# Head of the loop over images set at the first slot of an instruction fetch block on every engine

### What does this kernel compute?

```python
def _L0_conv_ref(x, ...):
    h = depthwise_conv_7x7(x, conv_w) + conv_b          # per channel, padding 3
    h = layernorm_over_channels(h) * ln_g + ln_b
    h = gelu(einsum('bhwc,cf->bhwf', h, w1) + b1)       # 96 -> 384
    h = einsum('bhwf,fc->bhwc', h, w2) + b2             # 384 -> 96
    return h * layer_scale + x

def _L1_attn_ref(x, ...):                               # tokens, 96 channels
    h = relu(_bn(einsum('bnc,hc->bnh', x, w1)))         # 96 -> 192
    X = fft(h, axis=1, norm='ortho')
    xr = relu(X.real * rd - X.imag * idg + rb)
    xi = relu(X.imag * rd + X.real * idg + ib)
    y = ifft(xr + 1j * xi, axis=1, norm='ortho').real
    return _bn(einsum('bnh,ch->bnc', y, w2))

def _L1_ffn_ref(x, W1, b1, W2, b2):                     # operands quantized to 8 bits
    return _qlinear(relu(_qlinear(x, W1, b1)), W2, b2)  # 96 -> 384 -> 96

x = _L0_conv_ref(x, ...)
t = to_tokens(x)
t = t + _L1_attn_ref(layernorm(t), ...)
t = t + _L1_ffn_ref(layernorm(t), ...)
return from_tokens(t)
```

### What was edited?

The loop over images is made by a call of the program builder that is told, for each engine, at which slot of an instruction fetch block the head of the loop has to lie: slot 0. The body of the loop, its order and its waits stay as they were.

```diff
@@ -603,7 +603,7 @@
             turn("start", -1)
             turn("first", 0)
             turn("second", 1)
-            with eng.Fori(2, NB - 1) as n:
+            with nc.Fori(2, NB - 1, engines=[eng.engine], head_slot={eng.engine: 0}) as n:
                 turn("steady", n)
             turn("last", NB - 1)
             turn("after", NB)
```

### Where does the old version spend its time?

One profiled execution on the slowest core, in us unless ns is written; L12 is line 12 of the kernel. 1 busy time (PEld: TensorE's weight loads), 2 busy tenths in 40 slices (PEclk: granted clock), 3 DMA queues, 4 the chain that ended last, 5 costly groups with the idle time before them and its releaser, 6 DMA issues.

```text
span 3917.5 us, 82954 instructions
## 1 busy us (share of the span) xinstructions
PE 3715.8 (95%) x21010; PEld 2691.4 (69%) x21010; DVE 2905.6 (74%) x9312; ACT 2459.0 (63%) x5250; POOL 1729.1 (44%) x2439
## 2 busy tenths in 40 slices
PE   4999995999999999999999999999999999999985
PEld 2444442677777777777777777777777777777774
DVE  1333332678888888888888888888888888888875
ACT  2344431467777776777777776777777667777765
POOL 1111125344555545555555555555555555555531
PEclk8999997999999999999999999999999999999996
DMA  6666662345545545455554455554555554455432
GB/s 165 163 163 163 164 172 85 107 130 139 138 137 138 138 137 137 138 138 138 138 138 138 136 136 138 138 137 137 138 138 138 138 138 136 138 138 138 126 107 59
DMA packets 402345, 535.27 MB, mean 137 GB/s; under 512 B 218553, under 2 KB 378793, under 8 KB 382761
## 3 DMA queue, kind: packets, MB, share of 16 engines
q1 hardware_dynamic: 387852, 513.23, 47.6%
q10 hardware_dynamic: 14272, 20.04, 2.1%
HBM read 296.64 MB, written 236.50 MB: 136 GB/s over the span
## 4 chain that ended last, share of the span: by engine, by line
PE 57%; issue 9%; POOL 9%; DVE 6%; DMA 1%; ACT 1%; DVEq 0%; POOLq 0%; SPq 0%; ACTq 0%
PE psum L1033 10%; PE psum L1027 10%; PE psum L1067 8%; POOL h_norm L727 7%; PE psum L1047 5%; PE psum L1096 4%; PE psum L1055 4%; PE psum L1078 3%; PE psum L1119 3%; PE psum L1089 2%; PE psum L1103 2%; PE psum L1077 2%; PE psum L1126 2%; PE psum L1076 2%; PE psum L1039 1%
## 5 line engine op out<-in xcount | busy, mean ns | idle before, releaser
L710 POOL TENSOR_TENSOR scales<-sums,minus_half 112x4 f32<-112x4 f32 (+1 forms) x480 | 638.9, 1333 | 896.8 <-DVE sums L880 812.9
L756 POOL TENSOR_TENSOR both<-plus,minus 128x224 f32<-128x224 f32 (+2 forms) x768 | 464.0, 625 | 735.4 <-DVE minus L946 666.7
L1033 PE MATMUL psum<-hid,w_sb 128*96 128x448 f32 x1344 | 542.1, 539 | 0.1
L1027 PE MATMUL psum<-hn,w_sb 96*128 96x448 f32 x1344 | 539.7, 541 | 0.9 <-ACT hn L777 0.8
L404 PE MATMUL c_psum<-c_xt,c_toeplitz 128*112 128x448 f32 x1152 | 476.2, 551 | 48.7 <-ACT c_xt L346 26.3
L441 DVE TENSOR_SCALAR c_h<-c_psum,c_bias 112x448 f32<-112x448 f32 x192 | 198.9, 1036 | 405.1 <-PE c_psum L404 405.1
L727 POOL TENSOR_SCALAR h_norm<-h,sums,scales 112x96 f32<-112x96 f32 x896 | 466.9, 534 | 0.7 <-PE psum L1020 0.3
L792 ACT ACTIVATE hid<-psum,b_sb 128x448 f32<-128x448 f32 x672 | 411.3, 634 | 85.5 <-PE psum L1027 49.5
L810 ACT ACTIVATE uw<-psum,spec 128x224 f32<-128x224 f32 (+2 forms) x768 | 360.0, 523 | 136.7 <-PE psum L1067 134.0
L1067 PEld LDWEIGHTS psum<-inner_dft,inner 112*128 112x128 f32 x2816 | 367.0, 192 | 60.6 <-issue 50.1
L1027 PEld LDWEIGHTS psum<-hn,w_sb 96*128 96x128 f32 x1344 | 250.4, 190 | 197.7 <-issue 169.9
(11 more groups left out here) (103 smaller groups left out, 6857.7 us busy)
## 6 DMA issues: line engine op xcount, KB each, us to landing
outer_spectrum<-outer SPq DMA_DIRECT2D x224, 336.0 KB
inner<-outer_spectrum SPq DMA_DIRECT2D x32, 1764.0 KB, 11.1
c_xpad<-x SPq DMA_DIRECT2D x96, 392.0 KB, 11.3
h_tokens<-c_h SPq DMA_DIRECT2D x24, 1568.0 KB, 8.4
h<-h_tokens SPq DMA_DIRECT2D x32, 1176.0 KB, 18.2
x_sb<-x SPq DMA_DIRECT2D x32, 1176.0 KB, 7.4
residual_stream<-t SPq DMA_DIRECT2D x224, 168.0 KB, 2.2
inner_inverse<-unmixed SPq DMA_DIRECT2D x224, 168.0 KB, 2.2
```

The lines of the kernel that those rows point to most:

```text
L710: nc.gpsimd.tensor_tensor(scales[which][:, at:at + w], su[:, :, 5], minus_half[:, 0:w], ALU.pow).then_inc(ready.sem, 1)
L756: last = nc.gpsimd.tensor_tensor(both[:, g % 2, kind, 0:w, k * PT // 2:(k + 1) * PT // 2], half(plus), half(minus), ALU.subtract if k else ...
L1027: pe.matmul(bank("M1", c, m, CW, 128), w1_sb[:, m * 128:(m + 1) * 128], hn[:, c * CW:(c + 1) * CW], start=True, stop=True).then_inc(m1_mad ...
L1033: last = pe.matmul(dst, w2_sb[:, m, :], hid[:, c % 2, m, :], start=(m == 0), stop=(m == KF - 1))
```

### How long did it take before?

| | |
|---|---|
| time, median of 3 runs | 3925.12 us (3923.28 to 3928.23) |
| the profiled execution | 3919.29 us, span 3917.5 us |
| TensorE (PE) busy | 3715.8 us, 95% of the span |
| VectorE (DVE) busy | 2905.6 us, 74% |
| ScalarE (ACT) busy | 2459.0 us, 63% |
| GpSimd (POOL) busy | 1729.1 us, 44% |
| mean granted clock of TensorE | 0.976 of full speed |
| instruction queues q14 and q8 | 198 packets with 1.62 MB, 23 packets with 0.38 MB |

### Faster or slower?

New time over old: 0.9986, so close to no change.

The kernel after takes 3920.18 us (median of 20 runs, 3915.21 to 3924.86) and the kernel before, beside it, 3925.41 us (20 runs, 3922.00 to 3929.67). The ratio is 0.9986 with a 95% interval of 0.998 to 0.9992: a small gain of about 5 us.

A forecast was written before the change was run, and what follows sets the result against it. TensorE was taken to bound the loop. At most about 8 us won there, less some us once for the filling, summed to about 5 us less: 3920 us, range 3910 to 3932 us.

The forecast's parts named there:

- TensorE is the bound and feels VectorE's lag only at line 1103: In the loop: TensorE busy 98.25 of 98.53 us a turn; at line 1103 it waits for line 957, 8.3 us in all.
- the lag is the fetch of instructions: At VectorE's jump back: line 957 starts 1.7 us after its data are ready, read as fetching the loop's instructions.
- ScalarE and TensorE have no such lag: At their own loop heads, TensorE and ScalarE show no gap like VectorE's 4.89 us in front of line 957.
- a head at slot 0 takes most of the lag away: At VectorE's loop head: if slot 0 needs fewer fetches behind the jump, most of its 1.7 us lag goes.
- the loop can give 8 us at the most: Over the whole loop: the most that can be won is about 8 us, 0.2%.
- The 7.8 us: TensorE's idle time in the loop, 28 turns times 0.28 us, equated with its 8.3 us of waits for line 957.
- the filling costs some us once: In front of the loop head: the filling may cost some us, once.
- The strongest way to the other side, a longer fetch behind the jump: At VectorE's jump: fetching a full block starts it 1.7 us later, 28 times, about 3973 us; slower by over 0.2%: 0.16.

### Why was the prediction right in its sum, and where its steps missed?

The prediction was 3920 us, about 5 us less; 5.2 us less were measured (3925.41 to 3920.18 us, ratio 0.998 to 0.9992). In what follows the jump is an engine's branch back at the end of a turn of the loop, the head the first instruction of the loop's body, the lag the time from one to the other, and the filling the slots that are filled up ahead of a head so that it lies at the slot that is set.

- Main cause. VectorE's 443 instructions are fetched anew in every turn of the loop, in packets of 8192 bytes with 128 instructions each, and VectorE begins each turn late. In the kernel before, the body ended just over the boundary of a packet: in every turn a packet was fetched about 1 us behind the jump, ahead of the head's packet, and the head came 5.63 us behind the jump. With the change that packet is gone (five packets a turn for six) and the head comes 5.22 us behind the jump. The 0.4 us were the end of a chain to TensorE: VectorE's first instruction (line 957) feeds TensorE's line 1103, and with the change TensorE no longer waits there (8.3 us in 21 waits before, none after). Over all kernels that were run, the four with a lag of 5.2 us or less have no such wait, and the four with 5.6 us or more have 8.3 to 15.3 us of it. With VectorE's head alone moved the kernel took 3916.93 us for 3929.77 (ratio 0.9957 to 0.9981); with every other head moved and VectorE's left it took 3935.67 us (ratio 1.0004 to 1.0023).
- That TensorE is the bound and feels VectorE's lag only at line 1103: right, as far as the runs show. When a hint of the jump cut the lag to 3.26 us, a turn took 98.47 us, no less than with the lag of 5.2 us (98.40 us).
- That the lag is the fetch of instructions: borne out by the packets, as the lag is shorter where the head's packet comes earlier (3.4 us behind the jump for 3.9 us). The Trainium skill, "Runtime: NRT & Kernel Launch", section "Instruction fetch mechanics", says that a taken branch outside the loaded window forces a fetch before execution goes on. The trace agrees for VectorE (5.63 us). The same section says that code is refilled in blocks of 16 KiB; the packets of VectorE's turns here have 8192 bytes and come one by one, 128 instructions apart, so the measurement goes by 8 KiB.
- That ScalarE and TensorE have no such lag: right (0.24 and 0.27 us behind the jump), though the rows it was read from do not hold TensorE's head, line 1027.
- That a head at slot 0 takes most of the lag away: wrong twice. Of 5.63 us only 0.4 went; line 957, which started 1.70 us behind the end of line 1096 (the matmuls that it needs) in a turn of before, still started 1.10 us behind it in a turn of after. It sufficed because TensorE had other matmuls (line 1033) to do until then. And it isn't the head's place that counts: with VectorE's head alone at slot 64, in the middle of a packet, the ratio was the same 0.9969 as at slot 0, and at slot 72, where the 443 instructions reach slot 514, over the boundary at 512, it was 1.0.
- That the loop can give 8 us at the most: the term was probably too small. VectorE's head alone brought 12.2 us by the ratio, though the interval reaches down to 7.5 us. The 7.8 us came from the idle time of one turn in one trace, of an execution faster than all the timed ones, and was set equal to the 8.3 us of waits at line 1103, of which that turn's list has none. The three traces of other kernels whose VectorE body ended over the boundary show 11.3 to 15.3 us of waits at line 1103. The kernels with VectorE's head at slots 64 and 72 take 98.51 and 99.00 us a turn, 13.7 us over 28 turns, and their times differ by 12.6 us. About 0.1 us a turn of what line 1103 gave was taken back where TensorE now waits for the DMA of `back` (3.9 us in 11 waits for 0.6 us in one).
- That the filling costs some us once: right in kind; the prediction named no mechanism for it. With TensorE's head alone moved the kernel took 3938.40 us for 3931.66 (ratio 1.0003 to 1.0021). So the sum came out partly by luck: the gain was probably under-sized and, by the trace, so was the price, and the two errors went against each other.
- The strongest way to the other side, a longer fetch behind the jump, did not come: at slots 0 and 64 VectorE's lag was shorter (5.1 to 5.2 us), and at slot 72 its 5.74 us lay among the 5.63 to 5.85 us of the kernels where its head was not moved.

What stays open: why a packet that itself takes some 0.4 us makes the head 0.4 us later (that it holds up the head's packet is read from their order alone), why the price of TensorE's entry differs from run to run (pauses of 2.4, 3.4 and 5.6 us), and why some traces have a wait of TensorE for GpSimd at line 1020 (some 6 us in the loop) and others none.

### What carries over to other kernels?

Look in the trace at the time from a loop's jump back to its first instruction, for each engine, and at the first work of that engine that the bound engine waits for. Where the body is fetched anew in every turn, choose the place so that its end stays short of a packet boundary (here 128 instructions), and move only that engine: aligning TensorE, whose head came 0.27 us behind its jumps back, cost some 5 us at the entry and brought nothing. A hint of the jump in VectorE's body, with no head moved, won as much as VectorE's head alone, as far as the intervals tell (3916.12 us for 3931.66). Before a bound is taken from one trace, compare that execution's time with the timed runs.

### What did the runs show of the hardware that was not expected?

- VectorE, with 443 instructions in a turn, reached its head 5.6 us behind the jump in the kernel before (median). ScalarE (315), GpSimd (151), SyncE (126) and TensorE (1389) needed 0.24 to 0.29 us in the same trace.
- Entered by a jump over the filling, the loop's first instruction came 3.1 us behind it on VectorE, 3.4 us on GpSimd and 7.4 us on SyncE in the kernel after, and 4.4 us on TensorE. Only TensorE's shows as a cost: with its head alone moved the ratio was 1.0012, with those of ScalarE, GpSimd and SyncE moved too 1.0013.
- Six packets of 8192 bytes a turn or five: the page's count of the instruction queue shows it too. Of after:

```profile
q14 instruction: 175, 1.43, 0.1%
```

It was 198 packets before; with VectorE's head alone at slot 0 it was 172, at slot 72 again 198.
